# Attention scores from two float32r parts on halves of the array, and projection pieces split into two matmuls of 64 rows

## The edit

The parts become two of float32r in place of three of bfloat16, three products of 16 rows per head in place of six. Even heads lie on partitions 0 to 63 of a stack and odd heads on 64 to 127. The eleven-head lag is odd, so the two score matmuls of a place always lie on different halves. Every projection or node piece at its twelve places becomes two accumulating matmuls of 64 rows, issued around the score matmuls, the second waiting on a semaphore for the first. `nodes` is copied by DMA into `xq`, `xk` and `xe`, from which the pieces read. The rows of ones in the key stack come by DMA in place of a VectorE memset, and the maxima are split in two parts.

```diff
-PARTS = 3
-ROWS = 6 * DH
-Q_PARTS = (0, 1, 0, 1, 2, 0)
-K_PARTS = (0, 1, 2, 0, 0, 1)
+PARTS = 2
+ROWS = 3 * DH
+SIDE = P // 2
+Q_PARTS = (0, 0, 1)
+K_PARTS = (0, 1, 0)
...
-        qparts, kparts = sb("qparts", [P, PARTS, S], BF16), sb("kparts", [P, PARTS, S], BF16)
+        qparts, kparts = sb("qparts", [P, PARTS, S], F32R), sb("kparts", [P, PARTS, S], F32R)
...
+        def of_head(stack, h, rows, lo=0, hi=S):
+            return stack[h % 2 * SIDE:h % 2 * SIDE + rows, h // 2, lo:hi].bitcast(F32R)
...
                     sp.dma_start(wqk[:, :], weights(wjd, c)[..., 0:QK]).then_inc(ld_qk, 16)
...
+                    sp.dma_start(xq[:, :], node_at(q_place(u))).then_inc(ld_qk, 16)
+                    sp.dma_start(xk[:, :], node_at(c // 5 * B + b)).then_inc(ld_qk, 16)
...
                         nc.gpsimd.tensor_tensor(parts[:, 0, :], src, unit_s, ALU.mult).then_inc(pool_own, 1)
-                        pool.wait_ge(pool_own, n + 3 * i + 1)
-                        nc.gpsimd.tensor_tensor(src, src, parts[:, 0, :], ALU.subtract).then_inc(pool_own, 1)
-                        pool.wait_ge(pool_own, n + 3 * i + 2)
-                        nc.gpsimd.tensor_tensor(parts[:, 1, :], src, unit_s, ALU.mult).then_inc(pool_own, 1)
-                        pool.wait_ge(pool_own, n + 3 * i + 3)
-                        nc.gpsimd.tensor_tensor(parts[:, 2, :], src, parts[:, 1, :], ALU.subtract).then_inc(done, 1)
+                        pool.wait_ge(pool_own, n + i + 1)
+                        nc.gpsimd.tensor_tensor(parts[:, 1, :], src, parts[:, 0, :].bitcast(F32), ALU.subtract).then_inc(done, 1)
...
+                def share(part, side):
+                    rows = slice(0, P) if part is None else slice((side + part) % 2 * SIDE, ((side + part) % 2 + 1) * SIDE)
+                    return rows, part != 1, part != 0
...
-                    last = mm(misc[:, lo:hi], wqk[:, 0:D], node_at(q_place(u), lo, hi), start=True, stop=True)
+                    last = mm(misc[:, lo:hi], wqk[rows, 0:D], xq[rows, lo:hi], start=leads, stop=ends)
...
                         for c in range(C):
+                            halved = live(v) and c % 2 == 1 and not (h % 2 and c == 1)
+                            if halved:
+                                at_least(pe, half_done, k)
+                                last = piece(v, r, h, c, 0, h % 2)
+                                if last is not None:
+                                    last.then_inc(half_done, 1)
+                                    k += 1
+                            if halved:
+                                second_scores(v, h, c, tu, th, tr_)
                             if live(v):
                                 n = ((UNITS * f + v) * H + h) * C + c
                                 at_least(pe, s_free, n - S_BANKS + 1)
-                                mm(s_ring[((r * H + h) * C + c) % S_BANKS][:, :], stack_q[r][0:ROWS, h, c * P:(c + 1) * P],
-                                   stack_k[r][0:ROWS, h, :], start=True, stop=True).then_inc(s_full, 1)
...
+                                mm(s_ring[((r * H + h) * C + c) % S_BANKS][:, :], of_head(stack_q[r], h, ROWS, c * P, (c + 1) * P),
+                                   of_head(stack_k[r], h, ROWS), start=True, stop=True).then_inc(s_full, 1)
+                            if not halved:
+                                second_scores(v, h, c, tu, th, tr_)
+                            if halved:
+                                at_least(pe, half_done, k)
+                                last = piece(v, r, h, c, 1, h % 2)
+                                if last is not None:
+                                    last.then_inc(half_done, 1)
+                                    k += 1
                             if h % 2 and c == 1:
                                 values(v, r, h)
...
+                            if not halved:
+                                piece(v, r, h, c, None)
```

More of the change, by code:

```diff
@@ L11 @@
 I32 = mybir.dt.int32
+F32R = mybir.dt.float32r
 P = 128
@@ L56, in hybrid_kernel @@
     xd = nc.dram_tensor("x_between", [B * S, D], F32, kind="Internal").ap()
-    pd = nc.dram_tensor("parts_between", [RING, 2, PARTS, D, S], BF16, kind="Internal").ap()
+    pd = nc.dram_tensor("parts_between", [RING, 2, PARTS, D, S], F32, kind="Internal").ap()
     sd = nc.dram_tensor("sums_between", [H, S], F32, kind="Internal").ap()
@@ L73, in hybrid_kernel @@
         nodes = sb("nodes", [P, SLOTS, B, S])
-        arena = sb("arena", [P, 2 * RING * H * S], BF16)
+        with nc.sbuf_tensor("arena", [P, RING * H * S], F32) as arena:
+            pass
+        stacks = sb("stacks", [P, 2 * RING, H // 2, S])
+        stack_one = sb("stack_one", [H // 2 * C, P], F32R)
         pt = sb("pt", [P, sum(PT_RING), S])
@@ L108, in hybrid_kernel @@
         rstd = sb("rstd", [P, 3, C])
-        stack_q = [arena[:, (2 * i) * H * S:(2 * i + 1) * H * S].rearrange("p (h s) -> p h s", h=H) for i in range(RING)]
-        stack_k = [arena[:, (2 * i + 1) * H * S:(2 * i + 2) * H * S].rearrange("p (h s) -> p h s", h=H) for i in range(RING)]
-        af = arena[:, :].bitcast(F32)
+        stack_q = [stacks[:, 2 * i, :, :] for i in range(RING)]
+        stack_k = [stacks[:, 2 * i + 1, :, :] for i in range(RING)]
+        af = arena
         at = [0]
@@ L490, in load_qk @@
                     sp.dma_start(wqk[:, :], weights(wjd, c)[..., 0:QK]).then_inc(ld_qk, 16)
+                    at_least(sp, nd_out, UNITS * f + capped(u, -5))
+                    if f and isinstance(u, int) and u < B:
+                        sp.wait_ge(node_st, 16 * (B + (u + 1 if u < FIRST else B)))
+                    sp.dma_start(xq[:, :], node_at(q_place(u))).then_inc(ld_qk, 16)
+                    sp.dma_start(xk[:, :], node_at(c // 5 * B + b)).then_inc(ld_qk, 16)
                 def load_v(u):
@@ L511, in move_maxima @@
                     for j in range(PARTS):
-                        sp.dma_start(stack_q[r][ROWS + j:ROWS + j + 1, :, :], mrow[j * H:(j + 1) * H, :]).then_inc(m_in, 16)
+                        for side in range(2):
+                            row = side * SIDE + ROWS + j
+                            sp.dma_start(stack_q[r][row:row + 1, :, :], mrow[j * H + side:(j + 1) * H:2, :].bitcast(F32)).then_inc(m_in, 16)
                 def store_parts(u, r, i):
@@ L526, in load_stacks @@
                             sp.wait_ge(w_turned, 4 * B)
+                    if isinstance(u, int) and u < RING:
+                        for row in (ROWS, ROWS + 1, SIDE + ROWS, SIDE + ROWS + 1):
+                            sp.dma_start(stack_k[r][row:row + 1, :, :].rearrange("p a (b c) -> p (a b) c", c=P),
+                                         stack_one[:, :].bitcast(F32)).then_inc(stack_ones, 16)
                     for i, stack, order in ((0, stack_q[r], Q_PARTS), (1, stack_k[r], K_PARTS)):
                         for at_part, part, n in part_runs(order):
-                            sp.dma_start(stack[at_part * DH:(at_part + n) * DH, :, :],
-                                         pd[r, i, part:part + n].rearrange("t (e h) s -> (t e) h s", h=H)).then_inc(stack_in, 16)
+                            for side in range(2):
+                                row = side * SIDE + at_part * DH
+                                sp.dma_start(stack[row:row + n * DH, :, :],
+                                             pd[r, i, part:part + n].rearrange("t (e a g) s -> g (t e) a s", a=H // 2, g=2)[side]).then_inc(stack_in, 16)
                 def store_sums(u, r):
@@ L716, in count @@
                     if stage == "m":
[L717 to L718 removed]
+                        return 2 * capped(v, AHEAD) + (v - 1) + base
+                    return 2 * (v + AHEAD) + capped(v, 0) + base
                 def step(v, r):
@@ L977, in maxima, with half_steps, project_q @@
                     for c in range(C):
-                        last = mm(t_ring[0][0:PARTS * H, c * P:(c + 1) * P], mparts[:, c, :, :].rearrange("p t h -> p (t h)"), identb[:, :],
+                        last = mm(t_ring[0][0:PARTS * H, c * P:(c + 1) * P], mparts[:, c, :, :].rearrange("p t h -> p (t h)"), identr[:, :],
                                   start=True, stop=True)
                     last.then_inc(m_full, 1)
-                def q_place(u):
-                    return (4 * (u // B) + 4) // 5 * B + u % B
-                def project_q(u, i):
+                def half_steps(v):
+                    if not isinstance(v, int):
+                        return half_steps(FIRST) + (v - FIRST) * 20
+                    return sum((3 if w >= 4 else 0) + (10 if w + 2 < UNITS else 0) + (5 if w + 1 < UNITS else 0) + (2 if w >= 3 else 0)
+                               for w in range(v))
+                def share(part, side):
+                    rows = slice(0, P) if part is None else slice((side + part) % 2 * SIDE, ((side + part) % 2 + 1) * SIDE)
+                    return rows, part != 1, part != 0
```

(102 more changed lines are left out.)

40 lines of the change are left out of this document (17 added, 23 removed).

## The computation

```python
def ffn(inputs):                       # inputs: layernorm(x), [8, 512, 128], all float32
    nodes, lind = {-1: inputs}, 0
    for c in range(6):
        nsrc = min(c + 1, 5); snode = c - nsrc
        eq, ek, ev = lind + nsrc - 1, lind, lind + nsrc // 2
        q = ew[c, 0] * (nodes[c - 1] @ We[eq] + be[eq])
        k = ew[c, 1] * (nodes[snode] @ We[ek] + be[ek])
        v = ew[c, 2] * (nodes[snode + nsrc // 2] @ We[ev] + be[ev])
        qh, kh, vh = heads(q @ Wq[c]), heads(k @ Wk[c]), heads(v @ Wv[c])   # 8 heads of 16
        attn = softmax(qh @ kh.T / sqrt(16))                                # 512 x 512 per head
        nodes[c] = act_w[c] * (heads_joined(attn @ vh) @ Wo[c]) + q
        lind += nsrc
    return layernorm(nodes[5])
```

## The kernel as it stood

| | before |
|---|---|
| median of 3 runs (lowest to highest) | 3180.15 us (3174.51 to 3180.65) |
| the profiled execution: time, span | 3174.11 us, 3172.3 us |
| mean granted TensorE clock | 0.945 |
| busy: TensorE, VectorE, ScalarE, GpSimd | 2903.2, 2417.1, 2090.6, 1538.9 us |
| TensorE weight loads (beside matmuls) | 1430.3 us |
| shares of the chain that ended last | PE 82%, POOL 5%, issue 4%, DVE 4%, ACT 2% |
| DMA | 344.99 MB, mean 109 GB/s |

### Profiler output for the unedited kernel

One profiled execution on the slowest core, in us unless ns is written; L12 is line 12 of the kernel. 1 busy time (PEld: TensorE's weight loads), 2 busy tenths in 40 slices (PEclk: granted clock), 3 DMA queues, 4 the chain that ended last, 5 costly groups with the idle time before them and its releaser, 6 DMA issues.

```text
span 3172.3 us, 71028 instructions
## 1 busy us (share of the span) xinstructions
PE 2903.2 (92%) x20799; PEld 1430.3 (45%) x20799; DVE 2417.1 (76%) x4401; ACT 2090.6 (66%) x4155; POOL 1538.9 (49%) x1714
## 2 busy tenths in 40 slices
PE   6759999999999999999666599999999999999993
PEld 4533444444444444443455334444444444444432
DVE  4558888888888888886476688888888888888852
ACT  2316777777777777776566367777777777777771
POOL 2134555555555555552576545555555555555515
PEclk9969999999999999999766699999999999999996
DMA  3134555555555555552011345555555555555522
GB/s 104 47 102 110 125 124 124 124 124 124 124 124 124 124 124 124 123 123 70 16 39 34 105 109 126 124 124 123 123 123 123 124 124 124 124 124 122 123 72 71
DMA packets 257430, 344.99 MB, mean 109 GB/s; under 512 B 63642, under 2 KB 208558, under 8 KB 238894
## 3 DMA queue, kind: packets, MB, share of 16 engines
q1 hardware_dynamic: 257326, 343.62, 45.0%
HBM read 220.25 MB, written 87.30 MB: 97 GB/s over the span
## 4 chain that ended last, share of the span: by engine, by line
PE 82%; POOL 5%; issue 4%; DVE 4%; ACT 2%; DMA 1%; SPq 1%; POOLq 0%; ACTq 0%; DVEq 0%
PE bank L1052 22%; PE bank L1071 22%; PE bank L1078 21%; PE bank L994 3%; PE bank L1014 3%; PE bank L1003 3%; PE bank L1028 3%; PE bank L1025 2%; DVE negm L1491 1%; POOL rstd L675 1%; ACT pt L1292 1%; POOL nodes L807 1%; PE bank L978 0%; SPq L456 0%; DVE arena L1528 0%
## 5 line engine op out<-in xcount | busy, mean ns | idle before, releaser
L1491 DVE TENSOR_REDUCE negm<-bank 128x1 f32<-128x512 f32 x3072 | 1906.7, 683 | 439.4 <-PE bank L1071 438.1
L1292 ACT ACTIVATE pt<-bank 128x512 f32<-128x512 f32 x3072 | 1667.7, 594 | 635.4 <-PE bank L1078 594.9
L1071 PE MATMUL bank<-arena 96*128 96x512 bf16 x3072 | 1180.6, 385 | 31.3 <-DVE negm L1491 26.6
L1078 PE MATMUL bank<-arena 99*128 99x512 bf16 x3072 | 1170.5, 382 | 11.0 <-ACT pt L1292 7.2
L1052 PE MATMUL bank<-pt,va 128*32 128x512 f32 x6144 | 768.2, 604 | 0.0
L745 POOL TENSOR_TENSOR qparts<-qh,unit 128x512 bf16<-128x512 f32 x96 | 99.9, 1041 | 985.9 <-ACT qh L1301 985.9
L1078 PEld LDWEIGHTS bank<-arena 99*128 99x128 bf16 x3072 | 297.7, 97 | 499.3 <-ACT pt L1292 378.4
L1071 PEld LDWEIGHTS bank<-arena 96*128 96x128 bf16 x3072 | 300.0, 98 | 471.1 <-issue 309.6
L1052 PEld LDWEIGHTS bank<-pt,va 128*32 128x32 f32 x6144 | 158.1, 109 | 291.7 <-issue 290.0
L758 POOL TENSOR_TENSOR o_low<-o_low,rcp_rows 128x512 f32<-128x512 f32 x96 | 122.8, 1279 | 97.7 <-DMA rcp_rows<-reciprocals_between 97.7
L994 PE MATMUL bank<-nodes,wqk 128*128 (+2 forms) x576 | 140.7, 329 | 16.3 <-DMA wqk<-projections 16.3
(11 more groups left out here) (169 smaller groups left out, 2799.9 us busy)
## 6 DMA issues: line engine op xcount, KB each, us to landing
arena<-parts_between SPq DMA_DIRECT2D x192, 384.0 KB, 5.6
arena<-parts_between SPq DMA_DIRECT2D x192, 256.0 KB, 5.9
parts_between<-qparts SPq DMA_DIRECT2D x96, 384.0 KB, 8.1
parts_between<-kparts SPq DMA_DIRECT2D x96, 384.0 KB, 2.5
xv<-nodes SPq DMA_DIRECT2D x102, 256.0 KB, 2.4
arena<-parts_between SPq DMA_DIRECT2D x192, 128.0 KB, 6.7
rcp_rows<-reciprocals_between SPq DMA_DIRECT2D x768, 32.0 KB, 1.8
wqk<-projections SPq DMA_DIRECT2D x96, 129.0 KB, 2.1
```

The source lines that it names most:

```text
L1071: mm(s_ring[((r * H + h) * C + c) % S_BANKS][:, :], stack_q[r][0:ROWS, h, c * P:(c + 1) * P], stack_k[r][0:ROWS, h, :], start=True, stop=T ...
L1078: mm(t_ring[c % T_BANKS][:, :], stack_k[tr_][0:ROWS + PARTS, th, c * P:(c + 1) * P], stack_q[tr_][0:ROWS + PARTS, th, :], start=True, stop ...
L1292: nc.scalar.activation(pt[:, keep(c, tr_, th), :], t_ring[c % T_BANKS][:, :], ACT.Exp, scale=float(DH) ** -0.5).then_inc(exp_done, 1)
L1491: nc.vector.tensor_reduce(out=negm[:, r, c, h:h + 1], in_=s_ring[((r * H + h) * C + c) % S_BANKS][:, :], op=ALU.max, axis=AX.X, negate=Tru ...
```

## Measured

New time over old: 1.2123, so slower.

| | before | after |
|---|---|---|
| median (lowest to highest) | 3177.59 us (3174.51 to 3180.65) | 3851.6 us (3847.07 to 3855.45) |
| the profiled execution's span | 3172.3 us | 3845.3 us |
| mean granted TensorE clock | 0.945 | 0.832 |

The ratio is 1.2123, with an interval of 1.2108 to 1.2138: the change costs 674 us. From the page of the kernel after: busy time by engine, the granted clock over the 40 slices, the chain that ended last by engine and by line, and the costliest groups that answer to those of before.

A forecast was written before the change was run, and what follows sets the result against it. TensorE was taken to bound both node network passes. Plain pairs save 4.4 us a unit, halved places return about 1.6 and maxima 0.3: net 2.5 us, 240 us over 96 units, so 2940 us, range 2840 to 3190.

The forecast's parts named there:

- more DMA for the copied nodes lies off the path that sets the end: Node network passes: extra DMA copying nodes, like less GpSimd work, was taken to lie off TensorE's path; no time given.
- float32r keeps bfloat16's pace and two halves run together: Score matmuls on TensorE: float32r assumed as fast as bfloat16, both array halves at once; no row showed either.
- 20 plain pairs fall from 0.44 to 0.22 us, 4.4 us a unit: Score pairs at each unit's places without a halved piece: 0.44 to 0.22 us each, 4.4 us less per unit.
- a halved place costs 0.85 us, and the maxima 0.3 us more: Each unit's 12 halved places: 0.85 us against 0.73, a node's higher, about 1.6 us back; float32r maxima add 0.3.
- VectorE stops the gain at some 2750 us: Node network passes: VectorE, busy 787 of 950 us, limits a unit to 22 us, some 2750 us in all.
- The count of 15 piece matmuls a unit: TensorE's work per unit before the change: 15 projection and node piece matmuls, put at 4.3 us.
- The other side: Score pairs stay at 0.44 us, halved pieces cost 2 to 3 us more per unit: 3400 us; slower given 0.23.

## Afterwards

### Why the prediction was wrong

The main cause: the copies of the nodes to fixed places wait too long to be issued, TensorE waits for them in every steady unit, and its clock falls to half in that wait. With that one wait on the DMA queue taken out ("early copies" from here on), the kernel took 3324.42 us in place of 3851.6, so 527 of the 674 us lost are this. The kernel before with only the copies added, issued as late, took 3482.76 us, in a single run, against 3176.8.

A unit is one node for one batch element, 96 in all. A place of a unit issues two score matmuls, a pair; at a halved place a pair stands between the two halves of a projection piece, and at a plain place it stands alone. A window is the stretch between two bursts of values: five plain and three halved places, with the pieces of one projection or of the node.

- **That more DMA for the copied nodes lies off the path that sets the end** is the step that failed, and it decided the outcome. The prediction put it at nothing, without a row for it. The amount of DMA was not the trouble: with early copies 156 GB/s flow in the steady stretch, against 124 before, and TensorE is busy 945.63 of 950 us. The trouble was the place of a wait. The kernel before waits on TensorE for a node of an earlier unit, which is written by then (between 500 and 1400 us no wait of TensorE for it is recorded). The change puts the same condition ahead of a DMA, though the copy needs only older nodes, which an earlier wait of the same queue already covers: the node is written at 1008.1 us, the second copy issued at 1009.33, and it lands at about 1011.7, while TensorE was ready for the projection some 2.6 us before. A condition that costs nothing where it is read can cost the whole latency of a transfer where it starts one.
- **The clock** was not in the sum at all. In the kernel after, the clock is at half for 10.24 us in each steady unit, from 0.8 to 0.9 us before the end of the wait on; that is why a wait of 2.6 us costs a unit 6.5 us (34.17 us against 27.71 with early copies). The window with the wait is 5.1 us longer, 2.6 of it the wait, and the three bursts of values without the maxima are together 1.4 us longer.
- **That float32r keeps bfloat16's pace and two halves run together** held. With early copies and the three pieces of a window put whole behind one place, so that pairs stand in a row, the distance falls from 0.34 us at the first step to 0.23 at the second, against 0.44 before. With early copies and whole pieces, not grouped, the two matmuls of a pair start 4 ns apart in the median. The Trainium skill, "TensorE: Matmul & The Clock Gate", in "Part 3: Packing small matmuls — row/col tiling", says that matmuls on different row groups start about 4 ns apart; the trace agrees.
- **That 20 plain pairs fall from 0.44 to 0.22 us, 4.4 us a unit,** failed, by a mis-sized term: the full pace was taken for every pair, but at most two plain pairs stand in a row here, with a halved place or a burst on either side. Such pairs take 0.34 to 0.60 us. That the first of a run pays for its weights (0.18 us a load, against 0.097 before), and the last for the drain ahead of what follows, is a reading of these distances; no run shows it apart. The k window with early copies, by the start of each place:

```profile
1005.35 0.50 PE L1147 MATMUL bank<-stacks 48*128 48x512 f32 x1
...
1005.69 0.46 PE L1035 MATMUL bank<-xk,wqk 64*128 64x176 f32 x2
...
1006.49 0.52 PE L1147 MATMUL bank<-stacks 48*128 48x512 f32 x1
...
1006.85 0.39 PE L1035 MATMUL bank<-xk,wqk 64*128 64x168 f32 x1
...
1007.48 0.46 PE L1147 MATMUL bank<-stacks 48*128 48x512 f32 x1
...
1008.04 0.41 PE L1035 MATMUL bank<-xk,wqk 64*128 64x168 f32 x1
...
1008.92 0.50 PE L1147 MATMUL bank<-stacks 48*128 48x512 f32 x1
...
1009.27 0.39 PE L1147 MATMUL bank<-stacks 48*128 48x512 f32 x1
...
1009.87 1.93 PE L1091 MATMUL bank<-pt,va 128*32 128x512 f32 x16
```

  The five plain places take 0.34, 0.36, 0.56, 0.35 and 0.60 us, 2.21 together; before they took 2.29, four at 0.44 or 0.45 and the last, ahead of the burst, 0.53. The three halved ones take 0.80, 0.63 and 0.88, 2.31 against 2.18. The means over all k windows between 500 and 1400 us are the same within 0.01 us, and the window is 4.51 us, against 4.47. The four windows of a unit together take 19.82 us with early copies and 18.88 before. So of the 4.4 us a unit next to nothing came.
- **That a halved place costs 0.85 us, and the maxima 0.3 us more,** was near: 0.77 us on average in that k window, and 2.33 against 2.06 us for the burst that holds the maxima. A node's places, put down as "higher", make its window 0.66 us longer (6.00 against 5.34).
- **That VectorE stops the gain at some 2750 us** never came into play. The count of 15 piece matmuls a unit is one short: the trace before has 1084 records in 34 units, two to a matmul, so 16. The forecast does not rest on it.
- **The other side** was priced at 3400 us, by another mechanism: float32r at half the pace, or halves that do not overlap. Neither came about, and the time was 3851.6.

With the wait gone the change is still slower by 147 us, where 240 us less were forecast. A steady unit takes 1.2 us more than before (27.71 against 26.51), or 115 us if all 96 units did. Most of it lies in the node's window (0.66), the burst with the maxima (0.27) and the q window (0.16). With early copies and whole pieces in place of halved ones the kernel took 3315.51 us; with early copies, halved pieces and half the work on VectorE and ScalarE it took 3313.78. So neither the halved pieces nor those two engines are all of it by themselves. With whole pieces, pairs and pieces stand further apart, and in part TensorE's weight loads wait for ScalarE, by 0.2 us in front of the second piece of the k window; with half the work on VectorE and ScalarE, TensorE and its weight loads wait longer for the maxima and for `xk` (7.4 and 8.0 us between 500 and 1400 us, against 2.3 and 1.9). Whole pieces and less work on those engines were not run together, so it stays open which of these would have to go first for the pairs to pay.

It also stays open why the clock is low for 10.24 us in the full change and mostly for 3.4 us with the copies alone. Scores on halves by themselves do not make the stretch long: with early copies and whole pieces the clock fell three times between 500 and 1400 us, for 3.41 us each.

### What to carry to other kernels

When a change puts a DMA between a result and its reader, move the wait with care: ask when the transfer can start at the latest for its data to be there, and wait for no more than the data need. A wait of 2.6 us on a saturated TensorE cost 6.5 us here, so look at the granted clock in and behind each wait. And price a faster matmul by the distance between starts among its real neighbours: a pair of 0.23 us behind other pairs cost 0.34 to 0.60 us between pieces and bursts.

### What the runs showed of the hardware

In a wait of about 2.6 us in an otherwise full stream the clock fell to half for 10.24 us, in each of 26 units. With bfloat16 scores on 96 rows and whole pieces a wait of 1.9 us was followed by 3.41 us of it in 20 of 30 units and by 6.83 in one. With float32r scores on halves and whole pieces put behind one place it fell 27 times for 3.41 us, though no recorded wait of TensorE was longer than 0.3 us.

Between float32r scores on halves of the array and a float32 piece on all of it, the starts lay 0.33 us apart on the way to the piece and 0.50 us on the way back. Between bfloat16 scores on 96 or 99 rows and the same pieces they lay 0.22 and 0.29 us apart. Whether the change of rows or the longer weight load makes the difference was not separated. A weight load of float32r took 0.18 us where one of bfloat16 took 0.097.
